# Attention over sixteen short sequences: the next front half a batch earlier, and causal masks of the maxima added by TensorE

## The edit

The front of batch n+3 (statistics, norm, transposes, projections, high part) now runs from head 6 to head 15 of pass n; before, that of batch n+2 ran from head 0 to head 8 of the same pass. In the layer with rotary embedding the split is finished in the first heads of the pass after. SyncE issues the first half of batch n+2's stack after `scores_k` of head 8 of pass n, with its parts already written, and the second half at the start of the next pass. The values `va` get a third buffer, and the tail of batch n-1 moves to heads 1 to 6. In l1a and l3a TensorE adds the mask to the scores with one more matmul for each query tile, and VectorE takes a plain maximum of each tile. l2a keeps its additions on VectorE. The passes, of which a few ran in a loop with two passes to a body, are now all written out, and the first `scores_q` has a pass of its own (n = -1).

```diff
+        self.by_matmul = self.causal and not self.alibi
-        va = [sb(f"va{i}", [P, TPB, H, HP]) for i in range(2)]
+        va = [sb(f"va{i}", [P, TPB, H, HP]) for i in range(3)]
...
 # SyncE
-                maxima_rows(n, i, 1)
-                if more2:
-                    parts_to_dram(n + 2, i)
-                if more1:
-                    maxima_rows(n + 1, 1 - i, 0)
-                if more2:
-                    for j in range(2):
-                        stacks(n + 2, i, s2_, j)
-                    inputs(n + 2, i, s2_, (local + 2) % B)
+                if has(n + 1):
+                    stacks(n + 1, (n + 1) % 2, (n + 1) // B, 1)
+                if has(n):
+                    maxima_rows(n, n % 2, 1)
+                if has(n + 2):
+                    parts_to_dram(n + 2, n % 2)
+                    stacks(n + 2, n % 2, (n + 2) // B, 0)
+                if has(n + 1):
+                    maxima_rows(n + 1, (n + 1) % 2, 0)
+                inputs(n + 3)
...
 # VectorE, maximum of head h
-                if l.masked:
+                if l.by_matmul:
+                    for t, (c0, c) in enumerate(l.spans()):
+                        m = dve.tensor_reduce(negm[:, t, h:h + 1], s1[h % 2][:, c0:c0 + c], AX.X, ALU.max)
+                elif l.masked:
...
 # VectorE, between the maxima of batch n+1
-                    layer_norm(n + 2, s2_)
+                        if h == 6:
+                            statistics(n + 3)
+                        if h == 8:
+                            normalised(n + 3)
+                        if h == 14 and not of(n + 3).rope:
+                            rest(n + 3, (n + 3) % 2)
...
 # ScalarE, between the exponentials of batch n
+                        if h == 10:
+                            transposed(n + 3)
+                        if h == 12:
+                            projected(n + 3, (n + 3) // B)
+                        if not of(n + 3).rope:
+                            if h == 13:
+                                high(n + 3, (n + 3) % 2, of(n + 3))
+                            if h == 15:
+                                middle(n + 3, (n + 3) % 2)
...
 # TensorE, scores_q
-                    m = pe.matmul(s1[h % 2][:, c0:c0 + c], stack[i][:, 0, h, t * P:(t + 1) * P], stack[i][:, 1, h, 0:c], start=True, stop=True)
+                    m = pe.matmul(out, stack[i][:, 0, h, t * P:(t + 1) * P], stack[i][:, 1, h, 0:c], start=True, stop=not l.by_matmul)
+                    if l.window:
+                        m = add(out, g.ident_bf[:, :], g.band_q[:, S - c:S])
+                    elif l.by_matmul:
+                        m = add(out[:, c - P:c], g.ident_bf[:, :], g.tri_q[:, P:S])
...
 # TensorE, between the heads
-                        if h == 1:
-                            transposes(n + 2)
-                        if h == 2:
-                            projections(n + 2, i, s2_)
-                        if h == (4 if layers[s2_].rope else 2):
-                            projection_v(n + 2, i, layers[s2_])
+                        if h == 10:
+                            transposes(n + 3)
+                        if h == 11:
+                            projections(n + 3, (n + 3) % 2, (n + 3) // B)
+                        if h == (13 if of(n + 3).rope else 11):
+                            projection_v(n + 3, (n + 3) % 2, of(n + 3))
```

More of the change, by code:

```diff
@@ L245, in attention @@
         clears = g.clears
-        SETUP = 2
+        SETUP = 3
         def stack_target(n, i, s):
@@ L251, in stack_target, with has, of @@
             return 64 * sum(dmas(l) for l in layers[:s]) + 8 * dmas(layers[s]) * (n - s * B - i) + 16 * dmas(layers[s])
[L253 to L274, removed]
+        def has(n):
+            return 0 <= n < N
+        def of(n):
+            return layers[n // B]
         @block.sync
@@ L283, in _, with context, load_mask @@
                 sp.dma_start(dst, src).then_inc(sem, 16)
[L285 to L292, removed]
+            def context(n):
+                if n >= 2:
+                    sp.wait_ge(v_psum.sem, v_psum.at(n - 2))
+                sp.dma_start(ctxT[:, n % 2, :], g.ctxT_dram[:, n % B, :]).then_inc(ctx_in[n % 2], 16)
+            def load_mask(n, k):
+                sp.wait_ge(mask_done[k].sem, mask_done[k].at(n % B - 1))
+                sp.dma_start(mi[k][:, :, :], of(n).full_mask[k][n % B]).then_inc(mask_in[k].sem, 16)
             def parts_to_dram(n, i):
@@ L325, in maxima_rows, with inputs @@
                                  mT[i][j][a * HH:(a + 1) * HH, :]).then_inc(max_in[i][j], 16)
[L327 to L336, removed]
-            start(sp, mask_in)
[L339 to L344, removed]
+            def inputs(n):
+                if has(n + 1) and of(n + 1).cross:
+                    context(n + 1)
+                if has(n) and of(n).full_mask is not None:
+                    load_mask(n, 0)
+                if has(n - 1) and of(n - 1).full_mask is not None:
+                    load_mask(n - 1, 1)
+            start(sp, mask_in)
+            for n in range(-1, 2):
+                inputs(n)
             if fresh:
@@ L353, in _, with body @@
                 sp.wait_ge(setup_v, 1)
-            def first():
-                parts_to_dram(0, 0)
-                for j in range(2):
[L358 to L367, removed]
-                maxima_rows(n, i, 1)
-                if more2:
-                    parts_to_dram(n + 2, i)
-                if more1:
-                    maxima_rows(n + 1, 1 - i, 0)
-                if more2:
-                    for j in range(2):
-                        stacks(n + 2, i, s2_, j)
-                    inputs(n + 2, i, s2_, (local + 2) % B)
+            def body(n):
+                if has(n + 1):
[8 more added lines that the diff above has]
+                inputs(n + 3)
             def last():
@@ L385, in last @@
                     sp.wait_ge(row_in, 32 + 64 * fresh)
-            first()
-            for n in range(N):
-                body(n, n % 2, n // B, n % B)
+            parts_to_dram(0, 0)
+            stacks(0, 0, 0, 0)
+            for n in range(-1, N):
+                body(n)
             last()
@@ L398, in buffers @@
             def buffers():
-                for i in range(2):
+                for i in range(3):
                     pool.memset(va[i][:, :, :, :], 0.0).then_inc(setup, 1)
                 pool.wait_ge(setup, SETUP)
-                for i in range(2):
+                for i in range(3):
                     m = pool.memset(va[i][:, :, :, DH:2 * DH], 1.0)
@@ L433, in low, with values @@
                 pool.tensor_tensor(parts[i][:, :, 2, :], qk[:, :, :], parts[i][:, :, 1, :], ALU.subtract).then_inc(lo_done.sem, 1)
-            def values(n, i, l):
+            def values(n, l):
+                i = n % 3
                 pool.wait_ge(v_done.sem, v_done.at(n))
                 pool.sem_inc(g.spare, 1)
-                pool.wait_ge(av_done.sem, av_done.at(n - 2))
+                pool.wait_ge(av_done.sem, av_done.at(n - 3))
                 pool.sem_inc(g.spare, 1)
@@ L452, in weigh @@
                 pool.tensor_tensor(prob[:, h % 8, S:384], prob[:, h % 8, S:384], alw[:, h, 0:P], ALU.mult).then_inc(weighed.sem, 1)
[L454 to L458, removed]
             def first():
@@ L468, in first @@
                 for n in range(2):
-                    front(n, n, l)
-                    values(n, n, l)
+                    if l.rope:
+                        turn(n)
+                    if not l.alibi:
+                        low(n, n)
+                    values(n, l)
                 if l.full_mask is not None:
                     mask(0, 0, 0, 0)
[L473 to L493, removed]
-                        weigh(n, h)
-                if more2:
-                    front(n + 2, i, layers[s2_])
-                    values(n + 2, i, layers[s2_])
@@ L499, in _, with body @@
-            turns(pool, first, body, lambda: None)
+            def body(n):
+                if has(n) and of(n).biased:
+                    pool.tensor_tensor(g.x[:, n % B, :].rearrange("p (t d) -> p t d", t=TPB),
+                                       g.x[:, n % B, :].rearrange("p (t d) -> p t d", t=TPB),
+                                       of(n).w["bo"][:, :].unsqueeze(1).to_broadcast([P, TPB, D]),
+                                       ALU.add).then_inc(bo_done[n // B].sem, 1)
+                if has(n + 1) and of(n + 1).full_mask is not None:
+                    mask(n + 1, (n + 1) // B, (n + 1) % 2, 1)
+                if has(n + 2) and of(n + 2).full_mask is not None:
+                    mask(n + 2, (n + 2) // B, n % 2, 0)
+                if has(n + 2) and n + 2 >= 2 and of(n + 2).rope:
+                    low(n + 2, n % 2)
+                for h in range(H):
+                    if has(n) and of(n).alibi:
+                        weigh(n, h)
+                    if h == 6 and has(n + 3):
+                        rstds(n + 3)
```

(211 more changed lines are left out.)

## The computation

```python
# l3a, for one batch; l1a also turns q and k and blocks keys over 128 back
x = layernorm(x_in)
q, k, v = split_heads(x @ W)                 # 16 heads x 256 x 8
scores = (q / sqrt(8)) @ k.T                 # 256 x 256 for each head
scores = where(pos_q >= pos_k, scores, -inf)
out = softmax(scores) @ v
x_out = x_in + merge_heads(out) @ Wo
```

## The kernel as it stood

| | before |
|---|---|
| time, median of 3 (range) | 2744.22 us (2734.04 to 2748.86) |
| the profiled execution: its own time, its span | 2733.08 us, 2731.4 us |
| TensorE / VectorE / ScalarE / GpSimd busy | 80% / 58% / 45% / 25% |
| mean granted TensorE clock | 0.886 |
| scores_q of l1a and l1x (one tile name), first to last matmul | 471.4 to 850.9 us |
| scores_q of l2a, first to last | 1101.5 to 1278.0 us |
| scores_q of l3a and l3x, first to last | 2158.5 to 2511.7 us |

### One profiled run, no edit

One profiled execution on the slowest core, in us unless ns is written; L12 is line 12 of the kernel. 1 busy time (PEld: TensorE's weight loads), 2 busy tenths in 40 slices (PEclk: granted clock), 3 DMA queues, 4 the chain that ended last, 5 costly groups with the idle time before them and its releaser, 6 DMA issues. The chain is left out here.

```text
span 2731.4 us, 51576 instructions
## 1 busy us (share of the span) xinstructions
PE 2175.8 (80%) x16527; PEld 1518.0 (56%) x16527; DVE 1590.6 (58%) x5976; ACT 1216.3 (45%) x3014; POOL 679.0 (25%) x828
## 2 busy tenths in 40 slices
PE   5758573677787798676799999999967677888898
PEld 3537452455554465455466666666655465655565
DVE  3437623555665544565577776776755566775444
ACT  3415221344555422344466666666633255555222
POOL 2121264221112000488323222232220101331000
PEclk9659786788888899799799999999988798999899
DMA  5010114223321000321000000000011233442000
GB/s 212 0 34 1 43 47 149 65 50 73 78 76 25 1 0 17 76 71 43 9 1 5 1 3 4 1 5 1 1 45 29 56 73 72 101 102 57 0 0 16
DMA packets 77909, 112.38 MB, mean 41 GB/s; under 512 B 12829, under 2 KB 57853, under 8 KB 76189
## 3 DMA queue, kind: packets, MB, share of 16 engines
q1 hardware_dynamic: 75650, 105.55, 14.8%
q0 software_dynamic: 2048, 4.20, 0.5%
HBM read 88.85 MB, written 22.18 MB: 41 GB/s over the span
## 5 line engine op out<-in xcount | busy, mean ns | idle before, releaser
L2746 ACT ACTIVATE l2x_prob<-l2x_prob,l2x_negm 128x256 f32<-128x256 f32 x512 | 254.4, 499 | 205.9 <-DVE l2x_negm L2649 205.8
L2649 DVE CUSTOM_DVE_ANT_0 l2x_prob<-l2x_s,l2x_mb 128x256 f32<-128x256 f32 x512 | 186.2, 419 | 157.2 <-PE l2x_s L2859 157.1
L2515 POOL TENSOR_TENSOR l2x_prob<-l2x_prob,l2x_rz 128x512 f32<-128x512 f32 x128 | 133.8, 1045 | 405.3 <-DVE l2x_rz L2637 405.3
L712 ACT ACTIVATE l1a_prob<-l1a_s 128x384 f32<-128x384 f32 (+1 forms) x256 | 135.1, 549 | 149.9 <-PE l1a_s L783 95.9
L712 ACT ACTIVATE l3a_prob<-l3a_s 128x384 f32<-128x384 f32 (+1 forms) x256 | 137.8, 545 | 133.6 <-PE l3a_s L783 129.9
L2661 DVE TENSOR_SCALAR l2x_probT<-l2x_pt 128x512 f32<-128x512 f32 x256 | 163.9, 681 | 0.8 <-PE l2x_pt L2872 0.8
L791 PE MATMUL l1a_s<-stack 128*128 128x256 bf16 (+1 forms) x512 | 101.9, 286 | 72.4 <-DMA stack<-in_zeros 40.1
L2859 PE MATMUL l2x_s<-l2x_qk 64*128 64x256 f32 x1024 | 146.4, 405 | 6.7 <-ACT l2x_qk L2726 4.7
L791 PE MATMUL l3a_s<-stack 128*128 128x256 bf16 (+1 forms) x512 | 99.1, 279 | 57.7 <-DMA stack<-in_zeros 53.3
L2883 PE MATMUL l2x_ob<-l2x_probT,l2x_va 128*64 128x256 f32 x1024 | 138.8, 392 | 0.0
L2872 PE MATMUL l2x_pt<-ident,l2x_prob 128*128 128x128 f32 x1024 | 132.8, 273 | 1.6 <-DVE l2x_probT L2661 1.6
(11 more groups left out here) (662 smaller groups left out, 5458.4 us busy)
## 6 DMA issues: line engine op xcount, KB each, us to landing
stack<-qk_parts SPq DMA_DIRECT2D x80, 288.0 KB
stack<-qk_parts SPq DMA_DIRECT2D x240, 96.0 KB
qk_parts<-l1a_parts SPq DMA_DIRECT2D x96, 64.0 KB, 2.0
qk_parts<-l3a_parts SPq DMA_DIRECT2D x96, 64.0 KB, 2.0
stack<-in_zeros SPq DMA_DIRECT2D x4, 896.0 KB
qk_parts<-l2a_parts SPq DMA_DIRECT2D x48, 64.0 KB, 2.0
area_a<-in_L_ffn_W SPq DMA_DIRECT2D x3, 1024.0 KB, 6.9
rows_out<-in_zeros SPq DMA_DIRECT2D x1, 2112.0 KB
```

The costliest lines, as they stand in the source:

```text
L712: act.activation(prob[:, h % 8, 0:l.KC], s2[h % 2][:, 0:l.KC], ACT.Exp).then_inc(exp_done.sem, 1)
L2515: pool.tensor_tensor(prob[:, k % 4, 1, :, :], prob[:, k % 4, 1, :, :], rz[:, k % 2, 1, :].unsqueeze(2).to_broadcast([P, TPB, S]), ALU.mult ...
L2649: m = dve.tensor_tensor_reduce(out=prob[:, k % 4, j, t, :], in0=s1[bank(h)][:, t * S:(t + 1) * S], in1=mb[:, i, :], scale=1.0, scalar=3e38 ...
L2746: m = act.activation(prob[:, k % 4, j, t, :], prob[:, k % 4, j, t, :], ACT.Exp, bias=negm[:, k % 2, j, t:t + 1], scale=-1.0, accum_out=row ...
```

## Measured

The kernel now needs 3.0% less time.

The kernel after takes 2661.46 us (median of 4 runs, 2658.01 to 2663.03) against 2743.4 us of before beside it: ratio 0.9703, 95% interval 0.9675 to 0.9732. That is 82 us less, 21 us short of the forecast of 2640 us and inside its range. The profiled span fell from 2731.4 to 2661.3 us, and the mean granted clock rose from 0.886 to 0.908.

What follows compares the result with a forecast made beforehand. TensorE was taken to set the pace in the attention stages, stopped once a batch by the stack. Gains of 75 + 20 + 5 = 100 us gave 2644 us; the prediction was 2640 us, between 2575 and 2700.

Steps and rivals of the forecast that it cites:

- The main cause: Attention stages: TensorE sets the pace and stops once a batch for the next stack, 67.8 us in l1a/l1x, 53.3 in l3a/l3x.
- The front's term: l1a, l1x, l3a, l3x: of 121.1 us of stack waits, 20 stay as start-up, 25 come back, about 75 go.
- The masks' term: l1a and l3a: plain maxima at 515 to 687 ns against 708 ns a masked head relieve VectorE; 20 us counted.
- The 5 us of the layer with position weights: l2a, paced by GpSimd's weighing, gains perhaps 5 us.
- The forecast's way to a slower kernel: Late maxima rows and second stack half: new 4 us waits in 32 batches, 128 us, about 2772 us; slower given 0.04.

## Review

### Why the prediction was right, and where its terms were wrong

**The main cause holds and is shown.** TensorE stood once a batch because the stack of the next batch was read back too late. With the front half a batch earlier these waits fell from 133.9 to 22.0 us, which is the three start-ups. The earlier front alone, with the masks left on VectorE, takes 2663.8 us against 2661.5 us of the whole change and about 2740 us of before. And with the whole change in place but the first half of the stack issued after 13 heads and not 8, the waits rise again by 49.6 us and the time by 55 us, to 2716.6 us. So most of the gain is the time at which the stack leaves. That kernel is still 0.7% faster than before, with 71.6 us of these waits against 133.9; whether the moved tail or the third buffer has a part in this rest was not tried.

**The front's term, 75 us, came out as a sum, but by luck.** The front alone took 75.6 us off the time (2739.4 to 2663.8 us). I had let 25 us of the removed waits come back as late DMAs, the maxima's rows queued behind the stack. No such wait came; even the 10.0 us that `scores_k` of l1a and l1x had waited for these rows before are gone. What came back is TensorE waiting for VectorE's parts of the maxima, 13.7 us before and 87.6 us after. The new place of the statistics put 1.1 us of VectorE's work, next to the residual's 0.4 us, between the maxima of heads 6 and 7, just ahead of the moment at which VectorE hands the first eight maxima over. Moving only the statistics to behind head 5, where VectorE had stood idle for 1.57 us, brings the kernel to 2616.6 us. Moving instead the transposes that wait, by one head, took nearly all of the named wait away (69.6 to 4.2 us) and left the time at 2656.7 us: the backlog was met one head later, 38.0 us of it ahead of `scores_q` and 24.9 us ahead of the next front's transposes.

These two waits, 112 us less and 74 us more, explain only 38 us of the 82 us gained. Half of the rest is in l1a and l1x, which took 379.5 us from first to last `scores_q` before and 323.3 us after. Of these 56 us the waits for the stack behind the start are 63 us less and those for the parts 29.5 us more. The other 22 us are nearly made up by 10.0 us for the maxima's rows, 3.9 us for VectorE's maxima, and 7.6 us less of TensorE's own busy time, although it had 256 matmuls more: its granted clock was 0.85 there before and 0.98 after. In l3a and l3x (353.2 us before, 334.8 us after) the two waits account for 17 of the 18 us. In l2a they are 10 us more in sum, yet it got no longer (176.5 and 177.1 us): TensorE's waits for GpSimd fell there by 11.8 us.

**The masks' term, 20 us, was the step that failed.** I had VectorE pay 708 ns for a masked head and only 515 to 687 ns, scaled from one long reduction, for the plain maxima. But two plain reductions take 2 x 350 ns in the mean: a short one costs as much as the masked instruction (354 ns). Only the separate reads of the accumulator (83 ns each) are gone, and these overlapped with the instruction that follows. Back to back, four plain heads took 2.34 us, 585 ns a head, and behind a masked pair of 128 and 256 columns the next pair started after 560 ns (2272.87 to 2273.43 us of the trace before). So VectorE won nothing, while TensorE got two matmuls more for each head. The masks alone, on the kernel before, gave 2748.2 us, 0.3% slower; with them taken out of the changed kernel it took 2663.8 us in place of 2661.5.

**The 5 us of the layer with position weights did not come**: 176.6 us from first to last maximum before, 177.2 us after. It had next to no stall on the stack to lose (12.8 us, of them 7.2 us ahead of its first batch), and TensorE's waits for the maxima's parts rose in it from 2.2 to 17.9 us. GpSimd, which multiplies its exponentials with the position weights, was busy for 84.9 of 100 us before and 83.5 after, and TensorE waited for it 35.1 us before and 23.3 us after: it sets much of the pace there, and what TensorE lost on the parts it waited less for GpSimd.

**Full masks gained nothing**: l3x took 179.7 us before and 179.9 us after, though its 17.4 us of waits for the stack went. Waits for the maxima's parts came in their place, 18.9 us against 4.5 us, up to 2.0 us at a time, and the granted clock, 1.00 from 2360 to 2460 us before, was 0.91 in most of its stretches after. With the statistics one head earlier the clock is 1.00 again and this attention takes 164.5 us.

**The rivals.** That written-out passes made the gain is out: the old kernel without its loops takes 2739.1 us, ratio 0.9995. The forecast's way to a slower kernel, new DMA waits of 4 us a pass, did not happen: the only waits for the stack that are left are the three at the start, 22.0 us.

### What to carry to other kernels

When work is moved into another half of a pass, look at what it displaces on the engine that does it: put it where that engine is idle, and never just ahead of the result on which another engine waits in order. A wait's name says where the delay is met, not where it is made: here moving the consumer shifted it, and moving the producer's extra work took half of it away. Before taking an operation away from a fused instruction, compare the two at the same shape: a fused add and maximum can take as long as the maximum alone.

### What the runs showed of the hardware that I had not expected

**VectorE stands still beside GpSimd.** VectorE makes the maxima's parts with two small instructions. The second, 0.17 us when alone, takes as long as a subtraction of GpSimd that starts just before it. Timeline of the kernel after, l3a:

```profile
2179.79 1.15 POOL L403 TENSOR_TENSOR l3a_parts<-l3a_qk,l3a_parts 128x512 bf16<-128x512 f32 x1 [9.44 <-ACT l3a_parts L649]
2179.82 1.15 DVE L544 SCALAR_TENSOR_TENSOR l3a_mparts<-l3a_negm,l3a_mparts 128x16 bf16<-128x16 f32 x1
...
2181.02 0.28 PE L789 MATMUL l3a_pa<-ident_bf,l3a_mparts 128*16 128x128 bf16 x2 [0.86 <-DVE l3a_mparts L544]
```

It is the hand-over of a pass's second eight maxima that is hit, and TensorE waits 0.86 us for it. The Trainium skill, page "SBUF — State Buffer", section "SBUF: two separate sides", says that a VectorE instruction with two SBUF inputs and a GpSimd instruction that reads SBUF take a shared pair of ports as a lock: the one that starts first has it for the whole instruction, the other is blocked. The trace agrees: the VectorE instruction has two SBUF inputs, GpSimd's subtraction reads SBUF and started 0.03 us earlier, and 0.17 us became 1.15 us, ending with GpSimd's. In the kernel before, the first of the two instructions, with one SBUF input, was hit as well: it took 1.18 us from 2253.47 us, beside a subtraction of 1.16 us from 2253.46 us. Whether the 18.0 us of waits at this hand-over (tile `pa`) would vanish if the two were kept apart was not tried.

**After a wait of 2 us inside a pass TensorE's clock was lower.** TensorE's timeline in l3x, kernel after:

```profile
2342.96 0.17 DVE L544 SCALAR_TENSOR_TENSOR l3a_mparts<-l3a_negm,l3a_mparts 128x16 bf16<-128x16 f32 x1
...
2343.19 0.28 PE L789 MATMUL l3a_pb<-ident_bf,l3a_mparts 128*16 128x128 bf16 x2 [2.04 <-DVE l3a_mparts L544]
...
2344.49 1.94 PE L827 MATMUL l3a_up<-l3a_prob,l3a_va 128*32 128x256 f32 x16
...
2351.13 1.07 PE L827 MATMUL l3a_up<-l3a_prob,l3a_va 128*32 128x256 f32 x16
```

After the wait of 2.04 us the sixteen matmuls of the values take 1.94 us, and 1.07 us a few heads later. The granted clock was 1.00 from 2337 to 2343 us, 0.50 from 2345 to 2347 us and 1.00 again from 2350 to 2356 us: TensorE fell from the higher of its two levels (2.4 GHz) to the lower (1.2 GHz) and came back. By stretches of 20 us the granted clock of l3x is 0.91 here (windows: PE, PEld, VectorE, ScalarE, GpSimd busy, clock, DMA share, GB/s):

```profile
2290.00:2310.00 20.00, 16.88 (x155) 11.09 (x148) 12.63 (x60) 10.97 (x22) 3.77 (x5) 0.91 0.37 105
2310.00:2330.00 20.00, 17.40 (x156) 11.76 (x157) 13.02 (x67) 10.93 (x22) 3.83 (x3) 0.91 0.32 84
```

and 1.00 with the statistics one head earlier:

```profile
2290.00:2310.00 20.00, 17.86 (x178) 12.26 (x176) 15.99 (x78) 12.90 (x27) 6.88 (x6) 1.00 0.40 109
2310.00:2330.00 20.00, 17.92 (x180) 12.23 (x179) 15.35 (x75) 11.88 (x25) 6.88 (x6) 1.00 0.40 109
```

In l1x a wait of up to 1.9 us at the same place left the clock at 1.00 in most stretches. What the clock is worth shows in the kernel with the maxima's transposes one head later. There TensorE waited 17.8 us in l3x for the maxima, their parts and their copies, nearly as long as the 19.1 us after, but never more than 1.4 us at a time. The granted clock was 1.00 and not 0.94, and the attention took 170.0 us in place of 179.9.
